# A top-2 router of a Mamba and mixture-of-experts layer: both choices from the logits, counts summed on TensorE, issue order redrawn

### What is the reference?

```python
def _L0_ffn_ref(x, gate_w, wg, wu, wd, sg, su, sd):
...
    scores = jax.nn.softmax(xf @ gate_w.T, axis=-1)
    _, idx = jax.lax.top_k(scores, TOP_K)          # TOP_K = 2 of E = 8
    weights = jnp.take_along_axis(scores, idx, axis=-1) * ROUTE_SCALE   # 1.0
    cw = jnp.zeros((N, E), dtype=xf.dtype)
    cw = cw.at[jnp.arange(N)[:, None], idx].add(weights)
...
    routed = jnp.einsum('ned,ne->nd', y, cw)
    shared = jax.nn.silu(xf @ sg.T) * (xf @ su.T) @ sd.T
    return (routed + shared).reshape(B, S, D)
...
    x = _layernorm(x + _L0_attn_ref(x, ...), axis=-1)
    x = _layernorm(x + _L0_ffn_ref(x, ...), axis=-1)
```

### Which lines change?

The router's order of work is turned around. Before, DVE subtracted the maximum of the logits, ACT took the exponential, DVE normed it and found both choices among the scores. After, both choices are found among the logits: where the difference from the maximum is 0 for the first, and after adding -1e30 at the first, the largest of the rest for the second. The exponential is taken of the seven that are left, the sum gets 1 for the first, and the score of the first is the reciprocal of the sum; the score of the second is worked out later, while the row numbers are made. The prefix sums of the counts over the four token tiles, four DVE additions, go to PE as three more matmuls of a matrix of ones on shorter and shorter pieces of `chosen`. The wait of PE for the counts is now for instruction 13 of 19 of the router, where it was for all 21. Several small tiles change between SBUF and PSUM: `pr` and `rest` move to SBUF, and the second choice is made in PSUM (`second`) and copied to SBUF (`one2`). The tables of places of all strands are new numbers; three pieces of them are shown.

```diff
@@ -20,95 +20,95 @@
 AT = {
...
-    "DVE_post": [69.7455, 72.2341, 75.7248, 76.2381, 92.2419, 92.6317, 97.5745, 97.5879, 97.7003, 101.538, 102.0096,
-        102.4032, 103.2736, 103.4473, 104.1086, 104.1995, 104.3957, 104.5013, 104.7274, 108.3777],
+    "DVE_post": [70.2695, 70.5812, 72.9624, 76.0972, 90.7358, 97.3949, 98.1925, 98.3552, 98.3866, 101.8196, 101.8196,
+        102.0463, 103.1871, 104.0486, 104.0723, 104.15, 105.0797, 105.1576, 106.6115, 110.6175],
...
-    "PE_last": [116.9247, 134.3016, 135.3106, 135.4616, 157.0287, 157.3683, 161.6732, 161.6732, 161.8686, 169.4891,
-        182.7276, 182.7281, 182.7281, 182.7991, 221.8756, 242.7607],
+    "PE_last": [148.2883, 149.1973, 153.0522, 154.1913, 154.8824, 155.9944, 159.5668, 162.4644, 165.7079, 175.0778,
+        175.2414, 265.0582, 298.7403, 299.2907, 305.5944, 305.9725],
...
@@ -246,9 +246,10 @@
         rs = {k: sb(f"rs_{k}", [P, NTB]) for k in ("pre", "mid", "post", "fin")}
         nb = {k: sb(f"nb_{k}", [P, NTB]) for k in ("pre", "mid", "post", "fin")}
         mx, sm, top2 = [sb(f"r1_{i}", [P, NTB]) for i in range(3)]
-        one1, one2, weight = [sb(f"r8_{i}", [P, NTB, NE]) for i in range(3)]
+        one1, one2, rest, pr = [sb(f"r8_{i}", [P, NTB, NE]) for i in range(4)]
+        weight = rest
         ones16, before16 = sb("ones16", [P, P], BF16), sb("before16", [P, P], BF16)
-        chosen, prefix = sb("chosen", [P, NTB, NE], BF16), sb("prefix", [P, NTB + 1, NE], BF16)
+        chosen = sb("chosen", [P, NTB + 1, NE], BF16)
         slot = sb("slot", [P, 2, NTB])
         slots = sb("slots", [P, NKEPT, 2, NTB], mybir.dt.uint32)
         count, bases = sb("count", [P, NE]), {o: sb(f"base{o}", [P, NE]) for o in sorted(set(OFF))}
@@ -275,9 +276,10 @@
 
         ps = [ctx.enter_context(nc.psum_tensor(f"ps{i}", [P, 512], F32)) for i in range(8)]
         psA, psH, psP, psE, psG = ps[0:2], ps[2:4], ps[4], ps[5], ps[6:8]
-        pr, eq, key, rest, pos = [psG[1][:, P + i * NTB * NE:P + (i + 1) * NTB * NE].rearrange(
-            "p (t e) -> p t e", e=NE) for i in range(5)]
-        key1, key2 = [psG[1][:, 3 * P + i * NTB:3 * P + (i + 1) * NTB] for i in range(2)]
+        eq, key, pos, second = [psG[1][:, P + i * NTB * NE:P + (i + 1) * NTB * NE].rearrange(
+            "p (t e) -> p t e", e=NE) for i in range(4)]
+        lm = psG[1][:, 2 * P + NTB * NE:2 * P + 2 * NTB * NE].rearrange("p (t e) -> p t e", e=NE)
+        next1, key1, key2, best2 = [psG[1][:, 3 * P + i * NTB:3 * P + (i + 1) * NTB] for i in range(4)]
         B_scratch = nc.dram_tensor("B_scratch", (NB, NS * T), F32, kind="Internal").ap()
 
         X_slots = [nc.dram_tensor(f"X_slots{i}", (ROWS, ROW), F32, kind="Internal").ap() for i in range(2)]
@@ -357,7 +359,7 @@
         s_up_d, s_tanh_d, s_silu_d, s_hidden_d = [sem(n + "_d") for n in ("up", "tanh", "silu", "hidden")]
         s_down_d, s_summed, s_var_last = sem("down_d"), sem("summed"), sem("var_last")
 
-        NROUTE, NMETA = 21, 18
+        NROUTE, NCHOSEN, NMETA = 19, 13, 18
         loads = [(norm1, "norm1"), (w_in, "in_proj_w"), (conv_w, "conv_w"), (conv_b, "conv_b"), (w_x, "x_proj_w"),
                  (w_dt, "dt_proj_w"), (dt_b, "dt_proj_b"), (A, "A_log"), (D_col, "D_param"), (w_out, "out_proj_w"),
                  (norm2, "norm2"), (w_m1, "mlp_w1"), (b1, "mlp_b1"), (w_m2, "mlp_w2"), (w_gate, "gate_w")]
@@ -559,7 +561,7 @@
             pool.memset(m_half[:], -0.5).then_inc(s_consts, 1)
             pool.memset(ones16[:], 1.0).then_inc(s_consts, 1)
             pool.memset(xin[0][:], 0.0).then_inc(s_consts, 1)
-            pool.memset(prefix[:, 0, :], 0.0).then_inc(s_consts, 1)
+            pool.memset(chosen[:, 0, :], 0.0).then_inc(s_consts, 1)
             for e in range(NE):
                 pool.memset(rank[:, :, e:e + 1], float(NE - e)).then_inc(s_consts, 1)
                 for o in bases:
@@ -843,8 +845,8 @@
                         act.wait_ge(s_x2_turned, per_batch(b, k, KD))
                         act.activation(mT[:, k, :], psG[k][:], ACT.Copy).then_inc(s_x2T, 1)
                     yield b
-                    act.wait_ge(s_route, b * NROUTE + 2)
-                    act.activation(pr, pr, ACT.Exp).then_inc(s_route_exp, 1)
+                    act.wait_ge(s_route, b * NROUTE + 6)
+                    act.activation(pr[:], rest[:], ACT.Exp).then_inc(s_route_exp, 1)
                     for q in range(2):
                         yield b
                         act.wait_ge(s_up_s, per_batch(b, q, 2))
@@ -1102,11 +1104,14 @@
                             yield from empty(b, 1)
                         elif q == 0:
                             yield b
-                            pe.wait_ge(s_route, (b + 1) * NROUTE)
-                            pe.matmul(psG[1][:, 64:64 + (NTB + 1) * NE], ones16[:], prefix[:].rearrange("p t e -> p (t e)"),
-                                      start=True, stop=False, skip_group_check=True)
-                            pe.matmul(psG[1][:, 64:64 + NTB * NE], before16[:], chosen[:].rearrange("p t e -> p (t e)"),
-                                      start=False, stop=True, skip_group_check=True).then_inc(s_rank_mm, 1)
+                            pe.wait_ge(s_route, b * NROUTE + NCHOSEN)
+                            for n in range(NTB):
+                                pe.matmul(psG[1][:, 64 + n * NE:64 + (NTB + 1) * NE], ones16[:],
+                                          chosen[:, 0:NTB + 1 - n, :].rearrange("p t e -> p (t e)"), start=(n == 0),
+                                          stop=False, skip_group_check=True)
+                            pe.matmul(psG[1][:, 64:64 + NTB * NE], before16[:],
+                                      chosen[:, 1:NTB + 1, :].rearrange("p t e -> p (t e)"), start=False, stop=True,
+                                      skip_group_check=True).then_inc(s_rank_mm, 1)
                         yield b
                         pe.wait_ge(s_hidden_s, per_batch(b, q, 2))
                         if (b, q) == (0, 0):
@@ -1309,47 +1314,51 @@
                     dve.wait_ge(s_gate_mm, b + 1)
                     dve.tensor_reduce(mx[:], lg, AX.X, ALU.max).then_inc(s_route, 1)
                     dve.wait_ge(s_route, done + 1)
-                    dve.tensor_tensor(pr, lg, wide(mx[:]), ALU.subtract).then_inc(s_route, 1)
+                    dve.tensor_tensor(lm, lg, wide(mx[:]), ALU.subtract).then_inc(s_route, 1)
+                    dve.wait_ge(s_route, done + 2)
+                    yield b
+                    dve.scalar_tensor_tensor(out=key, in0=lm, scalar=0.0, in1=rank[:], op0=ALU.is_equal,
+                                             op1=ALU.mult).then_inc(s_route, 1)
+                    dve.wait_ge(s_route, done + 3)
+                    dve.tensor_reduce(key1, key, AX.X, ALU.max).then_inc(s_route, 1)
+                    dve.wait_ge(s_route, done + 4)
+                    dve.tensor_tensor(one1[:], rank[:], wide(key1), ALU.is_equal).then_inc(s_route, 1)
+                    dve.wait_ge(s_route, done + 5)
+                    yield b
+                    dve.scalar_tensor_tensor(out=rest[:], in0=one1[:], scalar=-1e30, in1=lm, op0=ALU.mult,
+                                             op1=ALU.add).then_inc(s_route, 1)
+                    dve.wait_ge(s_route, done + 6)
+                    dve.tensor_reduce(next1, rest[:], AX.X, ALU.max).then_inc(s_route, 1)
+                    dve.wait_ge(s_route, done + 7)
+                    dve.tensor_tensor(eq, rest[:], wide(next1), ALU.is_equal).then_inc(s_route, 1)
+                    dve.wait_ge(s_route, done + 8)
+                    yield b
+                    dve.tensor_tensor(key, eq, rank[:], ALU.mult).then_inc(s_route, 1)
+                    dve.wait_ge(s_route, done + 9)
+                    dve.tensor_reduce(key2, key, AX.X, ALU.max).then_inc(s_route, 1)
+                    dve.wait_ge(s_route, done + 10)
+                    dve.tensor_tensor(second, rank[:], wide(key2), ALU.is_equal).then_inc(s_route, 1)
+                    dve.wait_ge(s_route, done + 11)
+                    yield b
+                    dve.tensor_scalar(one2[:], second, 1.0, None, ALU.mult).then_inc(s_route, 1)
+                    dve.tensor_tensor(chosen[:, 1:NTB + 1, :], one1[:], second, ALU.add).then_inc(s_route, 1)
                     yield b
                     dve.wait_ge(s_route_exp, b + 1)
-                    dve.tensor_reduce(sm[:], pr, AX.X, ALU.add).then_inc(s_route, 1)
-                    dve.wait_ge(s_route, done + 3)
+                    dve.tensor_reduce(sm[:], pr[:], AX.X, ALU.add).then_inc(s_route, 1)
+                    dve.wait_ge(s_route, done + 14)
+                    dve.tensor_scalar(sm[:], sm[:], 1.0, None, ALU.add).then_inc(s_route, 1)
+                    dve.wait_ge(s_route, done + 15)
                     dve.reciprocal(sm[:], sm[:]).then_inc(s_route, 1)
-                    dve.wait_ge(s_route, done + 4)
-                    yield b
```

(120 more changed lines are left out.)

31 lines of the change are left out of this document (removed), and 46 rows, old and new, of the table AT.

### What does the profiler show before the change?

How to read it: one execution, slowest core, us unless ns; L and a number is a source line. 1 busy time by engine, 2 the same in 40 slices (tenths; PEclk the granted TensorE clock), 3 DMA queues, 4 the chain that set the end, 5 groups by cost and what they waited for, 6 DMA issues and landing times. The chain is left out here.

```text
span 4877.6 us, 76499 instructions
## 1 busy us (share of the span) xinstructions
PE 4114.6 (84%) x21374; PEld 2848.8 (58%) x21374; DVE 4230.3 (87%) x6070; ACT 3579.0 (73%) x6521; POOL 3566.2 (73%) x2235
## 2 busy tenths in 40 slices
PE   3788888888888888888888888888888889888878
PEld 2455555555656665656665555665556666666565
DVE  4899999888988988998899999888999888898782
ACT  4767777777767777777788777787777787677754
POOL 4667677666666677777788777878778887688865
PEclk7999999999999999999999999999999999999999
DMA  2122422434334234333333333333334553455665
GB/s 92 48 88 86 116 87 78 115 118 139 117 117 132 94 119 119 91 101 118 94 98 106 99 107 105 102 100 111 100 106 127 137 138 116 121 156 157 181 164 117
DMA packets 348901, 550.96 MB, mean 113 GB/s; under 512 B 39345, under 2 KB 197170, under 8 KB 348354
## 3 DMA queue, kind: packets, MB, share of 16 engines
q1 hardware_dynamic: 279650, 448.40, 30.3%
q0 software_dynamic: 47616, 65.17, 6.6%
q10 hardware_dynamic: 21216, 32.51, 1.8%
HBM read 432.26 MB, written 180.80 MB: 126 GB/s over the span
## 5 line engine op out<-in xcount | busy, mean ns | idle before, releaser
L613 POOL TENSOR_TENSOR dBx<-dtx,Bbc 128x1024 f32<-128x1024 f32 x1024 | 2462.0, 2449 | 548.6 <-DVE hs L1248 528.7
L1248 DVE TENSOR_TENSOR_SCAN hs<-ps,dBx 128x512 f32<-128x512 f32 x2048 | 2400.8, 1206 | 233.8 <-ACT ps L779 134.0
L779 ACT ACTIVATE ps<-dt,A 128x512 f32<-128x512 f32 x2048 | 1392.8, 689 | 431.5 <-DVE hs L1248 398.2
L991 PE MATMUL ps<-ident,hs 128*128 128x128 f32 x8192 | 1270.8, 286 | 473.8 <-DVE acc L1264 345.6
L991 PEld LDWEIGHTS ps<-ident,hs 128*128 128x128 f32 x8192 | 954.2, 145 | 955.9 <-DVE acc L1264 589.8
L1264 DVE SCALAR_TENSOR_TENSOR acc<-ps,C_tok,acc 128x512 f32<-128x512 f32 x1664 | 1180.2, 735 | 160.4 <-PE ps L991 148.3
L648 POOL DMA_INDIRECT X_slots<-xs,slots x248 | 247.8, 999 | 268.0 <-DVE slots L1389 203.6
L672 POOL DMA_INDIRECT fx<-Y_slots,slots x224 | 354.0, 1580 | 70.2 <-issue 41.7
L1237 DVE SCALAR_TENSOR_TENSOR xc<-ps,conv_w,xc 128x511 f32<-128x511 f32 (+2 forms) x384 | 285.9, 745 | 48.6 <-ACT xc L743 39.7
L1155 PE MATMUL ps<-xsT,wx 128*128 128x128 f32 x2432 | 316.2, 279 | 5.2 <-ACT xsT L873 4.8
L1155 PEld LDWEIGHTS ps<-xsT,wx 128*128 128x128 f32 x2432 | 295.2, 194 | 34.0 <-issue 32.2
(11 more groups left out here) (222 smaller groups left out, 6237.8 us busy)
## 6 DMA issues: line engine op xcount, KB each, us to landing
Bbc<-B_scratch SPq DMA_DIRECT2D x512, 256.0 KB, 3.9
wx<-in_experts SPq DMA_DIRECT2D x304, 384.0 KB, 4.0
Y_slots<-zeros SPq DMA_DIRECT2D x228, 256.0 KB, 4.7
xin<-X_slots SPq DMA_DIRECT2D x304, 128.5 KB, 3.3
Y_slots<-xin SPq DMA_DIRECT2D x304, 128.0 KB, 1.7
xt<-in_x SPq DMA_DIRECT2D x32, 512.0 KB, 4.5
shared<-xt ACTq DMA_DIRECT2D x30, 512.0 KB, 3.9
fx<-shared SPq DMA_DIRECT2D x28, 512.0 KB, 5.3
```

The costliest lines, as they stand in the source:

```text
L613: pool.tensor_tensor(dBx[u % 3][:], dtx[b % 2][:, 2 * h:2 * h + 2, :], Bbc[g % NBB][:, n % CH:n % CH + 1, :].broadcast_to([P, 2, T]), ALU. ...
L779: act.activation(psA[s % 2][:], dt[b % 2][:, j, :], ACT.Exp, scale=A[:, j, n:n + 1]).then_inc(s_dA, 1)
L991: i = pe.transpose(psH[w % 2][:, j * P:(j + 1) * P], hs[(n * CT + j) % NHB][:, t * P:(t + 1) * P], ident[:])
L1248: dve.tensor_tensor_scan(hs[s % NHB][:], psA[s % 2][:], dBx[s // 2 % 3][:, s % 2, :], 0.0, ALU.mult, ALU.add).then_inc(s_scan, 1)
```

### How long did it take before?

| | before |
|---|---|
| time, median of 3 runs | 4866.85 us (4865.31 to 4877.16) |
| time of the profiled execution | 4879.34 us, span 4877.6 us |
| PE busy | 4114.6 us (84%), 21374 matmuls |
| DVE busy | 4230.3 us (87%), 6070 instructions |
| ACT busy | 3579.0 us (73%) |
| POOL busy | 3566.2 us (73%) |
| mean granted clock of PE | 0.962 of full speed |

### What happened to the run time?

New time over old: 0.9972, so close to no change.

| | before | after |
|---|---|---|
| time, median | 4877.16 us (4865.31 to 4890.42) | 4863.93 us (4854.14 to 4878.35) |
| ratio to before | 1 | 0.9972, 95% interval 0.9963 to 0.9982 |
| profiled execution, its span | 4879.34 us, 4877.6 us | 4861.18 us, 4859.4 us |
| PE / DVE busy | 4114.6 / 4230.3 us | 4115.4 / 4221.2 us |
| ACT / POOL busy | 3579.0 / 3566.2 us | 3569.9 / 3562.3 us |

The kernel became 0.28% faster, 13.7 us of 4877.

A forecast was written before the change was run, and what follows sets the result against it. The prediction took DVE's own work to set the pace in the steady periods (4230.3 us busy of 4877.6). Terms 14 + 10 - 2 = 22 us of gain, new order 0 within 20 us, gave about 4845 us, range 4808 to 4882 us.

The forecast's parts named there:

- Less router work on DVE: DVE's router: two of 21 instructions per batch go, net 0.4 us, with gaps 0.5 us per batch, 14 us of gain.
- 0.5 us per batch: DVE's router: the net saving of 0.4 us per batch with gaps included, over 31 to 32 batches.
- DVE's time is paid in full: Steady periods: DVE's own work sets the pace, so what leaves DVE comes off the time almost in full.
- The stretched instructions: DVE's sum `chosen`: about 15 us are stalls where POOL gathers; one source moves to PSUM, 10 us of gain counted.
- this danger: DVE's router: new SBUF-only scalar additions could stall behind POOL as a 1385 ns one did; part of the 4885 us case.
- Three more matmuls on PE: PE, counts: three extra matmuls are short and come where PE waits; 2 us of loss.
- The new order: Redrawn order of issue: put at 0 within 20 us.
- strongest case for the other side: DVE: scan stands 1 us longer per batch behind PE or ACT, new scalar additions stall: about 4885 us; slower had 0.17.
- the exponential's round trip: Router, DVE to ACT and back: cost DVE nothing before, so changing it brings nothing.

### Why was the prediction too high, and the main cause of the result?

The prediction had 22 us of gain, 0.45%, as the likeliest case and 4845 us as the time; measured were 13.7 us, a ratio of 0.9972 (0.9963 to 0.9982), 4863.93 us. The direction, to which the prediction gave a chance of 0.60, was right and the time lay in the range, but the gain was 0.62 of the forecast one. Ten us of the distance in absolute time come from the starting point: it was taken from a median of 4866.85 us of before, and more runs of before gave 4877.16, from which 4845 us would be a gain of 32 us. That the total came within 9 us of the forecast is in part luck, as a gain that was forecast became a loss and a gain without a term made up for it.

- **Less router work on DVE, put at 14 us: the size was right.** The groups of the router's instructions add up to 138.2 us before and 122.1 after. Without the stretched parts (14.8 and 9.7 us) that is 123.4 and 112.4 us, and the idle time between them fell from 18.0 to 15.4 us: 13.6 us less. (The prediction's own 0.5 us per batch makes 15.5 to 16 us in 31 to 32 batches, not 14; measured were 0.43.) That DVE's time is paid in full agrees with the runs: four dead additions on DVE in each batch, 23.8 us with the time between them, made the changed kernel 29 us slower (1.0031 against 0.9972), part of it at a lower clock of PE (see below).
- **The stretched instructions, put at 10 us of gain: this is the step that failed.** The sum of both choices did fall from 669 to 177 ns when one of its sources moved to PSUM. But the waits for GpSimd, 17.2 us in the trace before, were 28.3 us after: a swing of 21.1 us against the forecast. Seven copies of a group's counts, code that the change does not touch, went from 163 to 2512 ns on average because they now stand where GpSimd works: with the old router in the new order they take 2017 ns, with the new router in the old order 163. The two new scalar instructions were drawn out up to 1.9 and 3.5 us. The prediction named this danger for the new instructions but kept it out of the sum; it did not look at unchanged instructions whose neighbours in time would change. With the addition of 1 and the factor 0.5 left out, and reductions of the same size in their places, the changed kernel took 4852.29 us instead of 4863.93 (0.9951 against 0.9972), for 9.7 us of such waits less; the intervals of the two overlap. In the same run the copy of the counts was a reduction of 152 ns, and the subtraction behind it took 2437 ns in its stead.
- **Three more matmuls on PE, put at 2 us of loss: their work was right and the sign of the whole was wrong.** The matmuls of ones took 7.7 us where they had taken 5.7. But PE stood 11.1 us for the counts before, and 0.2 us after, since the counts wait for instruction 13 of the router and not for 21. The prediction gave this no term. It has a price: with PE waiting for instruction 17, and no other work, PE stood 20.0 us and the kernel took 31 us more (1.0036). In that kernel PE's granted clock was 0.948 instead of 0.957 and its same matmuls were busy 4150.9 us instead of 4115.4, so the 31 us are not the standing alone.
- **The new order, put at 0 within 20 us: wrong as a separate term.** Router and places are worth nothing apart. With the steps aligned, the new router in the old places was 0.94% slower than before and the old router in the new places 0.74% slower; together they are 0.28% faster. In the old places ACT's exponential, which now needs six router instructions where it needed two, stood 102.2 us for DVE, against 40.9 before and 47.0 after (its effect on DVE is small: the scan's wait for decay factors is 142.9 us there and 134.0 before; DVE's wait for the counts, 26.0 us where there was none, and for ACT's first product of the convolution, 59.1 against 39.7 us, weigh more); in the new places the old router held PE for 56.3 us. The prediction's strongest case for the other side, that the scan would stand 1 us longer per batch behind PE or ACT and that the new scalar additions would stall, came true in both parts: the scan's wait for ACT's decay factors grew from 134.0 to 170.1 us, 1.2 us per batch. The kernel did not become slower all the same, since other waits of DVE fell by more: its idle time in all went from 647.3 to 638.2 us.
- **That the exponential's round trip cost DVE nothing** was right for DVE (it stood 0.2 us ahead of the sum of exponentials in the kernel before) but leaves out ACT, which stood 40.9 us for the router before and 47.0 after.
- **PE's granted clock had no term.** It was 0.959 to 0.966 in the runs of before and 0.951 to 0.958 in those of the changed kernel. Among the runs of one of these two kernels, 0.001 less goes with 2.3 to 3.0 us more, by which the difference of the medians would be worth some 15 to 20 us (an estimate). That it cost this is not shown: no run changed the clock alone, and PE's busy time was 4114.6 us before and 4115.4 after.

The Trainium skill, SBUF — State Buffer, section "Who interferes with whom", says that a DVE instruction with two SBUF inputs contends with a GpSimd instruction that reads SBUF, that `tensor_scalar` can contend too, and that a `tensor_reduce` on trn2 never does. The traces agree: the addition with both sources in SBUF took up to 4984 ns and with one in PSUM at most 178, the scalar instructions in SBUF up to 3495, and the reductions in their place at most 163. By the rule of the Trainium skill, in the same section, that whoever issues first gets the shared ports for the whole instruction, the copy of the counts at 3567.73 us would go ahead of the product at 3568.49; by the trace it ended 0.03 us after that product. It had begun while GpSimd's indirect DMA was running, so that it was already held then is inferred.

**The main cause of the measured outcome:** in its new order the changed kernel has less on the loop that DVE and PE run through in every batch: the four additions are off DVE and PE does not stand for the counts. Putting just that part back, in the same order of issue, took 4900.07 us, 32 us or 0.66% more than the change, and 0.38% more than before. So in this order the part is worth more than the whole gain. What it would be worth in an order drawn for the kernel without it is not shown, as a router in places that were drawn for another one loses by that alone (0.74 and 0.94% above). Taken at 32 us, it leaves about 18 us that the rest of the change costs. Of these, 11 us are the grown waits for GpSimd, if each is paid one to one. How the other 7 us divide between the longer wait for decay factors, the lower clock of PE and misfit of places stays open: it would take an order drawn for each variant, which was not tried.

### What carries over to other kernels?

In a statically ordered pipeline at 84% and more on two engines, a shorter dependent chain can be worth as much as less work: here 20 us of an engine standing cost as much as 24 us of work added, and the two did not add. Set the granted clock and the busy time of PE beside the times before you price such a wait: the same matmuls were busy 35 us longer in the kernel that only waited later. A change of one stage and the order of issue must be judged as a pair, with the steps aligned, since either half alone can lose 0.7 to 0.9% where both together win 0.3%. Before counting a stretched instruction as a gain, list all instructions that could be stretched by the same neighbour, unchanged ones too: here such a wait moved to the next instruction with all its operands in SBUF.

### What did the runs show of the hardware?

- A DVE instruction on 8 numbers of one partition took 3.1 us when its operands lay in SBUF and GpSimd was at work on a 128x1024 product; it ended within 0.05 us of the end of that product. The addition of the two choices, 128x32 with both sources in SBUF, took 4.98 us behind two such products in a row. With a reduction of 152 ns in place of the copy, the subtraction behind it took 2437 ns on average.
- A reciprocal from SBUF to SBUF was never drawn out: in the kernel before, most of its 32 instances ran while GpSimd was at work on a 128x1024 product, and none took over 179 ns.
- The same 21467 matmuls were busy 4115.4 us at a mean granted clock of 0.957 and 4150.9 us at 0.948.
